# Vision block on eight cores: other order of the late tensor products, early factor growth on GpSimd, value bias seeded in its bank, another order of transfers

**Trace summary.** How to read it: one execution, slowest core, us unless ns; L and a number is a source line. 1 busy time by engine, 2 the same in 40 slices (tenths; PEclk the granted TensorE clock), 3 DMA queues, 4 the chain that set the end, 5 groups by cost and what they waited for, 6 DMA issues and landing times.

```text
span 87.7 us, 2591 instructions; the slowest of 8 cores (85.5 to 87.7 us)
## 1 busy us (share of the span) xinstructions
PE 74.4 (85%) x880; PEld 56.2 (64%) x880; DVE 53.0 (60%) x140; ACT 44.8 (51%) x98; POOL 26.9 (31%) x46
## 2 busy tenths in 40 slices
PE   2994997993399969999969999759996999999970
PEld 2981774771485656766457877538995577777740
DVE  4106955689937479999989956723988044222140
ACT  2408920570939758596895961301576498222200
POOL 6920000000037838777999760000300300000000
PEclk9999999999655899999999999999999999999999
DMA  0989999999850000194907898999102000000004
GB/s 0 236 181 280 271 321 323 317 333 271 187 189 0 11 0 7 47 189 125 126 4 168 224 202 221 220 202 196 22 2 2 7 0 0 0 0 0 0 0 135
DMA packets 6527, 11.01 MB, mean 125 GB/s; under 512 B 1716, under 2 KB 4980, under 8 KB 6004
## 3 DMA queue, kind: packets, MB, share of 16 engines
q1 hardware_dynamic: 6516, 10.86, 50.0%
HBM read 8.46 MB, written 2.40 MB: 124 GB/s over the span
## 4 chain that ended last, share of the span: by engine, by line
PE 57%; DMA 15%; DVE 8%; SPq 7%; issue 6%; ACT 2%; POOL 1%; DVEq 0%; ACTq 0%
PE bank L645 9%; PE bank L652 8%; PE bank L502 8%; DMA w_exp<-up_scratch 8%; DMA front<-in_front 7%; PE bank L398 5%; PE bank L618 4%; PE bank L476 4%; PE bank L529 4%; PE bank L608 3%; SPq L365 3%; SPq L369 3%; PE bank L514 2%; DVE rb L1073 2%; PE bank L596 2%
## 5 line engine op out<-in xcount | busy, mean ns | idle before, releaser
L502 PE MATMUL bank<-front,alpha_diag 128*128 128x288 f32 (+1 forms) x60 | 13.4, 371 | 1.0 <-DVE half_down L1035 1.0
L502 PEld LDWEIGHTS bank<-front,alpha_diag 128*128 128x128 f32 x60 | 9.3, 190 | 3.9 <-issue 2.2
L997 POOL TENSOR_SCALAR front<-u 128x648 f32<-128x648 f32 x10 | 9.1, 912 | 3.5 <-DVE u L1173 2.7
L1161 DVE SCALAR_TENSOR_TENSOR front<-front,u 128x648 f32<-128x648 f32 x10 | 9.7, 972 | 0.2
L645 PE MATMUL bank<-xnT,w_up 128*128 128x288 f32 x32 | 9.0, 412 | 0.7 <-DVE xnT L1122 0.7
L830 ACT ACTIVATE front<-front 128x648 f32<-128x648 f32 x10 | 7.4, 744 | 3.7 <-DVE front L1161 3.6
L652 PE MATMUL bank<-gT,w_down 128*128 128x288 f32 x32 | 8.6, 408 | 0.0
L398 PE MATMUL bank<-front 128*128 128x288 f32 x24 | 6.3, 413 | 1.5 <-DMA front<-in_front 1.5
L645 PEld LDWEIGHTS bank<-xnT,w_up 128*128 128x128 f32 x32 | 5.8, 190 | 2.6 <-issue 1.2
L1134 DVE TENSOR_TENSOR acc<-bank,rb 128x288 f32<-128x288 f32 x8 | 3.5, 455 | 6.5 <-PE bank L645 6.3
L652 PEld LDWEIGHTS bank<-gT,w_down 128*128 128x128 f32 x32 | 6.0, 190 | 1.8 <-issue 0.3
(11 more groups left out here) (130 smaller groups left out, 136.2 us busy)
## 6 DMA issues: line engine op xcount, KB each, us to landing
front<-in_front SPq DMA_DIRECT2D x6, 272.0 KB, 6.3
w_exp<-in_w_exp SPq DMA_DIRECT2D x1, 1028.0 KB, 13.2
up_scratch<-half_up SPq DMA_DIRECT2D x2, 514.0 KB, 6.2
w_exp<-up_scratch SPq DMA_DIRECT2D x4, 257.0 KB, 5.6
w_con<-in_w_con SPq DMA_DIRECT2D x1, 1024.0 KB, 15.2
down_scratch<-half_down SPq DMA_DIRECT2D x4, 256.0 KB, 4.0
w_con<-down_scratch SPq DMA_DIRECT2D x4, 256.0 KB, 8.4
w_attn<-in_wqk SPq DMA_DIRECT2D x1, 512.0 KB, 9.0
```

Of the source, the lines that this page charges most:

```text
L502: ins = pe.matmul(held[hg][PART_BANK[x]][:, PART_AT[x]:PART_AT[x] + width], alpha_diag[:, hg, x * NF + f, :], n[:, c % NBUF, x * MAIN:x * ...
L997: pool.tensor_scalar(n[:, c % NBUF, :], u[:, c % UBUF, :], 1.0, ROUND, ALU.mult, ALU.add).then_inc(rounded, 1)
L1161: dve.scalar_tensor_tensor(out=n[:, c % NBUF, :], in0=n[:, c % NBUF, :], scalar=ROUND, in1=u[:, c % UBUF, :], op0=ALU.subtract, op1=ALU.su ...
```

**Starting point.**

| | before |
|---|---|
| time, median of 2 runs | 90.0 us (88.74 to 91.27) |
| the profiled execution's own time | 89.27 us |
| its span, slowest core (core 3) | 87.7 us |
| spans of cores 0 to 7 | 87.3, 86.2, 85.8, 87.7, 86.7, 86.4, 86.9, 85.5 us |
| mean granted TensorE clock, cores 0 to 7 | 0.980, 1.000, 1.000, 0.959, 0.980, 0.980, 0.980, 1.000 |

**Reference program.**

```
h = patches(x) @ W_proj.T + b_proj + pos_emb            # 64 x 36 tokens, E = 256
a = layernorm(h)
q, k, v = a @ Wq.T + bq, a @ Wk.T + bk, a @ Wv.T + bv   # 16 heads of 16
sim = q k^T / 4 / (|temperature| + 0.1)
scores = sum_f alpha_f * sin(2 pi sim / freq_f + phi_f) # 5 frequencies
w = sigmoid(scores); w = w / (sum(w) + 1e-10)
h = h + (layernorm((w v) @ Wo.T + bo) * gamma + beta)
t = butterfly(layernorm(h) @ W_exp + b_exp, up_weights) + up_bias    # 1024 wide, 10 stages
y = butterfly(gelu(t), down_weights) @ W_con + b_con + down_bias
out = h + y
```

**Change tried.**

- Factors: `grow` of up_low, down_high and the first four steps of up_high run on GpSimd ahead of its first use of tokens; before, the first two were VectorE's, between the centred tokens and the reciprocal of the deviations.
- Values: one product of zeros opens the bank of v, ScalarE writes the bias into it, all value products add to it, and the bank is copied out by VectorE (bands 0 and 1) and ScalarE (bands 2 and 3, in rounds 7 and 8).
- Transfers: wqk goes ahead of the factors, the factors ahead of wvo; w_con and what follows are issued once the rest values are done; the way back of w_exp is issued ahead of the stores of the folded down weights.
- TensorE: `fold_up_bias` goes ahead of the first output projection, the first high fold ahead of the second; the down fold goes ahead of the first hidden blocks; the last four contractions run one output half after the other. The table of banks follows. ScalarE copies out the down fold before it loads the Gelu table.

The diff (three new semaphores are left out):

```diff
@@ -93,16 +93,16 @@
 
     front = [("tok", ek) for ek in range(EC)]
     front += [("mu",), ("var",), ("k", 0), ("q", 0), ("k", 1), ("q", 1)]
-    names = [(name, i % 6) for i, name in enumerate(front)]
+    names = [(name, 6 if name[0] == "var" else i % 6) for i, name in enumerate(front)]
     names += [(("s", 0, 0), 4), (("s", 0, 1), 5), (("v",), 3), (("vr",), 0), (("s", 1, 0), 1), (("s", 1, 1), 2)]
     names += [(("fold", 0, r, g), (4, 5, 1, 2)[g]) for r in range(2) for g in range(DIAG)]
     names += [(("fold", 1, g), (4, 0, 1, 2)[g]) for g in range(DIAG)]
     names += [(("o", 0), 6), (("o", 1), 7), (("hbT", 0), 1)]
     names += [(("val", hg, vp), (0, 2, 3, 1)[2 * hg + vp]) for hg in range(HG) for vp in range(2)]
-    names += [(("oT", 0), 4), (("hbT", 1), 0), (("oT", 1), 5), (("ub",), 2), (("up", 0, 0), 3), (("bT",), 1)]
+    names += [(("oT", 0), 4), (("hbT", 1), 0), (("ub",), 2), (("oT", 1), 5), (("up", 0, 0), 3), (("bT",), 1)]
     names += [(("up", 0, 1), 0), (("up", 1, 0), 4), (("up", 1, 1), 5), (("mean",), 1), (("hT", 0), 3), (("hT", 1), 0)]
-    names += [(("m1", 0), 2), (("m1", 1), 4)] + [(("down", g), (6, 7, 5, 1)[g]) for g in range(DIAG)] + [(("rb2",), 3)]
-    names += [(("m1", m), (0, 5, 1, 2, 4, 3)[m - 2]) for m in range(2, NB)]
+    names += [(("down", g), (2, 4, 1, 5)[g]) for g in range(DIAG)] + [(("m1", 0), 3), (("m1", 1), 0), (("rb2",), 2)]
+    names += [(("m1", m), (4, 1, 5, 3, 0, 2)[m - 2]) for m in range(2, NB)]
     order = {}
     for name, bank in names:
         order[name] = (bank, sum(b == bank and other[0] != "o" for other, (b, _) in order.items()))
@@ -338,15 +341,15 @@
                 if c == SMALL_AFTER:
                     load("small", small[:, :], t["small"])
                 load(f"front{c}", front[:, CHUNKS[c]:CHUNKS[c + 1], :], t[f"front{c}"])
-            load("up_low", factors["up_low"][:, :], t["up_low"])
             load("wqk", w_attn[:, 0:2], t["wqk"])
-            load("down_high", factors["down_high"][:, :], t["down_high"])
+            for h in ("up_low", "down_high", "up_high"):
+                load(h, factors[h][:, :], t[h])
             load("wvo", w_attn[:, 2:4], t["wvo"])
+            load("bv", row_bv[:, :], t["rows"][1].partition_broadcast(P))
             load("w_exp", w_exp[:, :, :], t["w_exp"])
+            wait_filled(sp, "vr")
             load("w_con", w_con[:, :, :], t["w_con"])
-            load("bv", row_bv[:, :], t["rows"][1].partition_broadcast(P))
-            for h in ("up_high", "down_low"):
-                load(h, factors[h][:, :], t[h])
+            load("down_low", factors["down_low"][:, :], t["down_low"])
             load("bo", row_bo[:, :], t["rows"][2].partition_broadcast(TT))
             load("gamma", row_gamma[:, :], t["rows"][0].partition_broadcast(TT))
 
@@ -359,15 +362,15 @@
                 for g in range(DIAG):
                     wait_drained(sp, "fold", 0, r, g)
                 sp.dma_start(up_slots[r], half_slots[:, r]).then_inc(up_stored, 16)
+            sp.wait_ge(up_stored, 16 * 2)
+            for g in range(DIAG):
+                sp.dma_start(w_exp[g * SPAN:(g + 1) * SPAN, :, :].rearrange("p b e -> p (b e)"), up_rows[g])\
+                  .then_inc(loaded["up_back"], 16)
             for g in range(DIAG):
                 wait_drained(sp, "fold", 1, g)
             for g in range(DIAG):
                 sp.dma_start(down_rows[g], half_down[g * SPAN:(g + 1) * SPAN, :, :].rearrange("p b e -> p (b e)"))\
                   .then_inc(down_stored, 16)
-            sp.wait_ge(up_stored, 16 * 2)
-            for g in range(DIAG):
-                sp.dma_start(w_exp[g * SPAN:(g + 1) * SPAN, :, :].rearrange("p b e -> p (b e)"), up_rows[g])\
-                  .then_inc(loaded["up_back"], 16)
             sp.wait_ge(down_stored, 16 * DIAG)
             for g in range(DIAG):
                 sp.dma_start(w_con[g * SPAN:(g + 1) * SPAN, :, :], down_back[g]).then_inc(loaded["down_back"], 16)
@@ -506,7 +509,9 @@
 
             def main_values(quarter):
 
-                b = open_turn(pe, "v") if quarter == 0 else banks[turn["v",][0]]
+                b = banks[turn["v",][0]]
+                if quarter == 0:
+                    pe.wait_ge(v_seeded, 1)
                 for k in range(EC):
                     pe.wait_ge(xT_ready, k + 1)
                     for img in (2 * quarter, 2 * quarter + 1):
@@ -514,7 +519,7 @@
                             ins = pe.matmul(b[32 * band:32 * band + 32, img * SLOT:(img + 1) * SLOT],
                                             xnT0[:, k, img * TOK:img * TOK + MAINK],
                                             w_attn[:, 2, k, band * SLOT:(band + 1) * SLOT],
-                                            start=(img == 0 and k == 0), stop=(k == EC - 1), skip_group_check=True)
+                                            start=False, stop=(k == EC - 1), skip_group_check=True)
                 if quarter == 3:
                     close_turn(ins, "v")
 
@@ -582,6 +587,11 @@
                     pe.matmul(banks[bank][:, 512 - cols:], zeros[:, 0:P], zeros[:, 0:cols], start=start, stop=True,
                               skip_group_check=True)
 
+            def zero_values():
+
+                pe.matmul(banks[turn["v",][0]][:, :], zeros[:, 0:P], zeros[:, :], start=True, stop=True,
+                          skip_group_check=True).then_inc(v_bank_zeroed, 1)
+
             def zero_rest_of_sums():
 
                 free = held[0][0][:, ACC_AT[1]:]
@@ -646,13 +656,12 @@
                                     start=(k == 0), stop=(k == EC - 1))
                 close_turn(ins, "m1", m)
 
-            def contract(m):
+            def contract(m, ek):
                 pe.wait_ge(gelu_done, m + 1)
-                for ek in range(EC):
-                    ins = pe.matmul(y_tile(ek), w_down[:, m, ek * P:(ek + 1) * P], gT[:, m, :],
-                                    start=(m == 0), stop=(m == NB - 1))
-                    if m == NB - 1:
-                        ins.then_inc(y_ready, 1)
+                ins = pe.matmul(y_tile(ek), w_down[:, m, ek * P:(ek + 1) * P], gT[:, m, :],
+                                start=(m == 0), stop=(m == NB - 1))
+                if m == NB - 1:
+                    ins.then_inc(y_ready, 1)
 
             def turn_residual():
                 tiles = [open_turn(pe, "hT", ek) for ek in range(EC)]
@@ -666,6 +675,7 @@
             pe.wait_ge(zeros_ready, 1)
             keep_clock(8)
             pe.wait_ge(psum_cleared, len(CLEARED))
+            zero_values()
             tokens()
             keep_clock(1)
             token_means()
@@ -707,6 +717,7 @@
             accumulate(9)
             pe.wait_ge(v_main_ready, 1 + 4)
             wait_drained(pe, "v")
+            pe.wait_ge(v_copied, 1)
             pe.wait_ge(v_rest_ready, 1 + 4)
             for hg in range(HG):
                 pe.wait_ge(rest_spread[hg], QUADS)
@@ -714,38 +725,42 @@
                 values(hg)
             turn_out(0)
             turn_base(1)
-            out_proj(0)
-            turn_out(1)
             pe.wait_ge(loaded["up_back"], 16 * DIAG)
             pe.wait_ge(diag_ready, DIAG)
             fold_up_bias()
+            out_proj(0)
+            turn_out(1)
+            fold_up_high(0, 0)
             out_proj(1)
-            fold_up_high(0, 0)
             turn_up_bias()
             fold_up_high(0, 1)
             fold_up_high(1, 0)
             fold_up_high(1, 1)
             spread_mean()
             turn_residual()
+            pe.wait_ge(loaded["down_back"], 16 * DIAG)
+            pe.wait_ge(grow_step["down_low"], HALF)
+            fold_down("down_low", [("down", g) for g in range(DIAG)])
             for ek in range(EC):
                 for c in range(2):
                     wait_drained(pe, "up", ek, c)
             for m in range(2):
                 hidden(m)
-            pe.wait_ge(loaded["down_back"], 16 * DIAG)
-            pe.wait_ge(grow_step["down_low"], HALF)
-            pe.wait_ge(oc_ready, NT)
-            fold_down("down_low", [("down", g) for g in range(DIAG)])
             spread_rstd("rb2", 2)
             for m in (2, 3):
                 hidden(m)
-            for m in range(NB):
+            pe.wait_ge(oc_ready, NT)
+            for m in range(4):
                 if m % 2 == 0:
-                    for g in range(2) if m == 0 else (m // 2,):
-                        wait_drained(pe, "down", g)
-                contract(m)
-                if m + 4 < NB:
-                    hidden(m + 4)
+                    wait_drained(pe, "down", m // 2)
+                for ek in range(EC):
+                    contract(m, ek)
+                hidden(m + 4)
+            for c in (2, 3):
+                wait_drained(pe, "down", c)
+            for ek in range(EC):
+                for m in range(4, NB):
+                    contract(m, ek)
 
         @block.scalar
         def _(act):
@@ -842,6 +857,24 @@
                 b = wait_filled(act, "fold", 1, g)
```

(63 more changed lines are left out.)

**Outcome.** The edit cost 2.2% of the run time.

The changed kernel took 90.83 us in the median of 11 runs (90.48 to 96.83), against 91.34 us of 10 runs before (88.74 to 96.22). Over the undisturbed runs of both, which leaves out those with a die at a lower granted TensorE clock (some 5 us longer) and those more than 1.5% above their kernel's fastest, the ratio is 1.0225 (95% interval 1.0146 to 1.0305). So the change made the kernel slower, though the interval does not settle whether by more than 2%. The medians of all runs point the other way by 0.6%, as five of the ten runs before lay between 90.95 and 92.23 us; the fastest run is 90.48 us after and 88.74 before, and the spans of single cores, further down, agree with the ratio. The prediction was 85.4 us.

What follows compares the result with a forecast made beforehand. TensorE, in its fixed order, and what it waits for were taken to set the end. Gains of 1.4 + 1.2 + 0.7 + 0.46 = 3.8 us, perhaps 0.5 us of clock, from 89.3 to 90.0 us: about 85.4 us, range 83.5 to 87.6.

Steps and rivals of the forecast that it cites:

- Front: Ahead of the scores: with down_high's growth on GpSimd, the reciprocal of the deviations starts about 1.4 us earlier, everything behind it too.
- I expect a shift made ahead of it to pass through: Sine stage: it keeps VectorE and PE both full, so time gained ahead of it reaches the end; no separate size.
- The clock: Slowest core, mean granted clock 0.959: a shorter idle before the scores may give some of it back, by estimate 0.5 us.
- Middle: Around the output projections: w_exp lands early, bias fold and first high fold fill PE's waits of 0.9 and 0.5 us: about 1.2 us.
- Tail: Kernel's end: down fold moves into the wait for xnT, 0.7 us; one output add leaves the end, 0.46 us.
- The term of 0.46 us: Last contractions: first output half summed under the second's products, so one add of 0.46 us leaves the end.
- The way to slower that was named: w_con, queued near 28 us, takes 15.2 us, stalls down_high's fold; added ScalarE copies delay last sines: about 92 us; slower 0.03.

**Why the prediction was wrong.**

**The main cause.** The change holds w_con (1 MB) and three smaller loads until the rest values are done, so that they are issued from 26 us on and still run at 33 to 36 us, together with the first store of the folded up weights. That is when TensorE's next block of code comes over the same DMA engines. Measured from TensorE's passing of the block before, at instruction 700, the block for its instruction 956 began to move after 3.1 to 5.1 us, where it had been 1.1 to 1.7 us before the change. TensorE, in a fold of 64 short instructions that multiplies the second half of the up weights by their low factors, stopped at instruction 956 and went on 1.4 to 2.1 us after the block had landed: the fold took 1.4 to 3.8 us in the eight cores, 0.72 before. The new load list alone, put into the kernel before, brought the same pause in seven of eight cores and mean spans from 86.4 to 87.6 us; with the hold alone taken out of the changed kernel the fold took 0.72 to 0.81 us in all cores, the block began to move 1.1 to 1.9 us after instruction 700, and mean spans fell from 87.5 to 84.5 us (both over cores at a mean granted clock of 0.95 or more, the last pair on different chips). So that the hold makes the pause is shown by putting it in and by taking it out; that the pause is a wait for code is inferred, from its place in the program and from the block's landing. The Trainium skill, "Runtime: NRT & Kernel Launch", section "Instruction fetch mechanics", says that a sequencer refills its program in 16 KiB blocks of 256 instructions; the trace agrees, with 16,384-byte packets and pauses 256 and 512 instructions apart. It calls the cost of a block boundary "mostly hidden"; here up to 2 us of it was not.

**Front, forecast 1.4 us: right.** The reciprocal of the deviations was to start 1.4 us earlier once VectorE was rid of the growth; it did by 1.45 us (17.74, not 19.19), the scores by 1.14 us in the median of the cores, and the lead was 2.3 us at the end of the rest values. Of that, about 1.0 us is the clock's, as the cores that ran at full clock before ended them 1.3 us later than the changed kernel's.

**"I expect a shift made ahead of it to pass through": the step that failed.** The sine stage was taken to pass the lead on, since VectorE and TensorE were full there. They were full, but the code that TensorE runs is a further supply, and nothing in the rows that were read shows it until it is late. In the median of the cores, a lead of 2.16 us at the start of the second low fold was 0.0 us at its end; ScalarE waited 3.2 us and VectorE 2.4 us (slowest core) for the fold's result, as both copy it out between sines.

**The clock, forecast 0.5 us back: it went elsewhere.** Before, five of eight cores had a stretch at half the clock (1.2 of 2.4 GHz) between 22 and 30 us, behind TensorE's idle time of 2.8 us ahead of the scores, which all eight had. That idle time fell to 1.5 us and no core had such a stretch there. But three cores (1, 5 and 7, those with the longest folds, 3.3 to 3.8 us) had one between 36 and 42 us, straight behind the pause, and two (0 and 3) one between 55 and 61 us, behind the pause in the bias fold. The half-clock stretches that had gone came back behind the new pauses, in five of eight cores again.

**Middle, forecast 1.2 us gained: 0.9 us lost.** The expanded weights w_exp were to come back from scratch earlier, so that the bias fold and the first high fold could fill two waits. The mechanism that was named did work: w_exp's way back landed at 53.77 us, 4.5 us earlier, and the bias fold began 3.3 us earlier. But this fold of 16 short products now stands across instruction 1468, and took 1.2 to 3.1 us in seven cores, 0.62 before, with the first output projection behind it. Its block of code, too, had landed only 1.3 to 1.6 us before TensorE went on, against 4.7 to 7.1 us before the change; why it comes so late is open, since the core with the longest pause moved only 137 GB/s of data from 52 to 55 us (others up to 350), and the pause stayed in some cores when the weights were not held. From the end of the values to the end of the second projection, core by core: 6.2 us before, 7.1 us after, and 5.5 us in the two cores at full clock with the weights not held. So without the pauses 0.7 us of the 1.2 was gained. With the weights not held, putting the projection first again made the bias fold a plain 0.62 to 0.71 us in all cores, but gained no more than 0.1 us of mean span; the order was not the main cause.

**Tail, forecast 0.7 and 0.46 us: about 0.3 and 0.** The down fold was to fill TensorE's wait of 0.7 us for xnT, the normalized tokens. From the second output projection's end to the first contraction it took 12.14 us before and 11.83 us after (12.12 in one core), and from the spreading of the mean on 8.54 and 8.26 us. The wait for xnT was filled, but TensorE now stands 0.36 us ahead of the down fold, and waits 0.7 us for the mean of the second layernorm:

```profile
PE bank L444 <- DVE mean L1156: 0.7, 1, 0.7
```

In the chain of waits VectorE's statistics (62.0 to 65.6 us) stand there, where TensorE's high folds stood before; one of these folds now lies ahead of the second projection and no longer covers them. The contractions themselves took 12.00 us, 11.87 before. The term of 0.46 us was mis-sized: before, the first half's add was over 0.03 us before the last add started, and the last add started 0.18 us behind the last product in both kernels. So finishing the first half's add earlier, by some 1.5 us, could take nothing off.

**The way to slower that was named** (92 us, by a late w_con) had the right transfer and the wrong victim: w_con took 6.9 us, not 15.2, and the fold of down_high never waited for it.

**What to carry to other kernels.**

Before moving transfers into a quiet stretch of the DMA engines, look at whether the stretch is in use by code: count the instructions of the longest program, mark each block boundary, and see what the engines do in the half block ahead of it. A stretch of many short instructions across a boundary, with bulk transfers in flight, is where "issue" pauses appeared here. Among the long products of the sine stage the block for instruction 1212 landed 6 to 9 us before TensorE needed it, in both kernels. A gap in transfers that looks wasted can be what keeps the program fed.

**What the runs showed of the hardware.**

- A 16,384-byte code block took 0.9 to 2.1 us to move, in idle as in busy stretches; what changed under load is when it started. The one for instruction 956 began to move 1.1 to 1.9 us after TensorE had passed instruction 700 in all 40 cores profiled without the held loads, and 2.9 to 5.2 us after it in all 16 of the changed kernel and of the kernel before with the new load list. With the loads held and the projection first it was 4.0 to 5.0 us in six cores, and 1.7 and 2.5 us in the two that had paused one block earlier. Whether its request waited in a DMA engine or was made late was not tried.
- With the late weights not held, 34 of 80 core runs had a granted clock of 0.82 to 0.84, against none of 56 for the kernel before on the same chip in the same call. On the other chip it was 60 of 64 with the weights not held and 28 of 32 with them held and the projection first, against 14 of 56 before. So it does not hang on the pauses alone. In the profiles the lower clock starts at 11 to 13 us, long before the pauses, and it can hold for a pair of cores of a die and not for the other pair. Why these kernels meet it more often is open; it decides whether they are of use.
- Taking away one idle stretch ahead of TensorE does not by itself give the clock back: in the changed kernel the half-clock stretch stood behind one of the new pauses, in five of eight cores, as it had stood behind the old one in five before.
